# A graph kernel on 8192 nodes: 32x32 transposes on VectorE and one float32 product per tile in place of TensorE transposes and three split products

## The edit

The rows of A in a block and the columns in a tile are picked differently (the nodes are renumbered), so that VectorE can transpose four 32x32 quadrants of a tile at once, from SBUF to SBUF. Quadrant q of the partitions holds the columns of the q-th quarter of a 2048-column range. One float32 matmul per tile takes the place of the three split ones, and ScalarE and VectorE no longer split anything. A chunk of A is now 512 rows x 2048 columns, 4 MB, in two slots instead of four of 1 MB; it is loaded by four DMAs, one for each quadrant of 32 partitions, all issued by SyncE. ScalarE alone sums the rows in pass 0, and a small matmul adds the quadrants. In pass 0 a block `b` also multiplies its transposed tiles by the rows of v1 that are already there (`both`, 4b of the 64 tiles), and pass 1 does only the rest: 2b of its 32 steps are left out in block b, and whole chunks are not loaded where nothing of them is left, so that 40 chunks are loaded in place of 64. Pass 0 and pass 2 load 64 chunks each. Loops over the blocks are unrolled.

```diff
+    SUP = 2048
+    NS = N // SUP
+    CW = SUP // NQ
+    G = IB // Q
+    CSTEPS = CW // (2 * Q)
+    SLOTS = 6
...
+    ORDER = [list(range(NB)), [b for n in range(NB // 2) for b in (n, NB - 1 - n)], list(range(NB))]
+    steps, chunks, first_step, last_step = [], [], [{}, {}, {}], [{}, {}, {}]
+    for phase in range(3):
+        for b in ORDER[phase]:
+            own = b // NS
+            sups = {0: [(own + 1 + n) % NS for n in range(NS)], 1: list(range(own, NS)), 2: list(range(NS))}[phase]
+            first_step[phase][b] = len(steps)
+            for sup in sups:
+                at = 2 * (b % NS) if phase == 1 and sup == own else 0
+                chunks.append((phase, b, sup, len(steps), CSTEPS - at))
+                for pp in range(at, CSTEPS):
+                    both = phase == 0 and 4 * sup + pp // 2 < b
+                    steps.append((phase, b, sup, pp, len(chunks) - 1, both))
+            last_step[phase][b] = len(steps) - 1
+    FRONT = last_step[1][ORDER[1][-1]] + 1
+    FRONT_CHUNKS = steps[FRONT][4]
...
+    def quadrant(t, b, q):
+        sup, k4 = b // NS, b % NS
+        return t[sup * SUP + q * CW:sup * SUP + (q + 1) * CW, :].rearrange(
+            "(t k i) f -> k i t f", k=NS, i=Q)[k4]
+    def chunk_of(b, sup, q):
+        own, k4 = b // NS, b % NS
+        c = sup * SUP + q * CW
+        return adj[own * SUP:(own + 1) * SUP, c:c + CW].rearrange("(g k i) n -> k i g n", k=NS, i=Q)[k4]
...
+        v0 = at("v0", [P, NT, P], f32, 0)
+        z_raw = at("z_raw", [P, N], f32, 0)
+        big1 = at("big1", [P, N], f32, 0)
+        res = at("res", [P, TI, P], f32, 0)
+        v1 = at("v1", [P, NT, P], f32, 32)
+        z_lo = at("z_lo", [P, N], f32r, 32)
+        v3 = at("v3", [P, NT, P], f32, 32)
+        part = at("part", [P, NB, IB], f32, 64)
+        z_hi = at("z_hi", [P, N], f32r, 64)
+        a_nat = [at(f"a_nat{s}", [P, G, CW], f32, 96 + 32 * s) for s in range(2)]
+        big0 = at("big0", [P, N], f32, 128)
+        bigw = [big0, big1]
+        a_t = [at(f"a_t{s}", [P, 2, IB], f32, 160 + 4 * s) for s in range(SLOTS)]
...
+        def load_chunk(eng, n, quadrants):
+            phase, b, sup, _, _ = chunks[n]
+            if n >= 2:
+                before = chunks[n - 2]
+                wait(eng, tr_done, before[3] + before[4])
+                if before[0] == 0:
+                    wait(eng, rs_act, G * (n - 1))
+            for q in quadrants:
+                eng.dma_start(a_nat[n % 2][q * Q:(q + 1) * Q, :, :], chunk_of(b, sup, q)).then_inc(a_in[n % 2], 16)
...
+            load_chunk(sp, 0, range(NQ))
+            load_v0(sp, 1)
+            load_chunk(sp, 1, range(NQ))
+            sp.dma_start(w0_nat, w0).then_inc(w0_in, 16)
+            for i, w in ((1, w1), (2, w2)):
+                sp.dma_start(w_sb[i][:, :], w).then_inc(weights_in, 16)
+            for i, b in enumerate((b0, b1, b2)):
+                sp.dma_start(b_sb[i][:, :], b.partition_broadcast(P)).then_inc(weights_in, 16)
+            load_v0(sp, 3)
...
+            for n in range(2, NS * NB):
+                load_chunk(sp, n, range(NQ))
+                b = n // NS
+                if n % NS == 2 and b > 0:
+                    load_x(b)
+                if n % NS == 3 and b > 0:
+                    save_x1(b - 1)
+            for n in range(NS * NB, FRONT_CHUNKS):
+                load_chunk(sp, n, range(NQ))
+                if n == NS * NB + 2:
+                    save_x1(NB - 1)
+            load_chunk(sp, FRONT_CHUNKS, range(NQ))
...
+            sp.wait_ge(gr_done, NT * JC)
+            for n in range(NS - 1):
+                load_v3(n)
             for s in range(2):
                 save_v3_tile(NT - 2 + s, s)
             for s in range(2):
                 sp.wait_ge(v3_out[s], 16 * (NT // 2))
-            load_piece(XP - 1, v3_dram)
+            load_v3(NS - 1)
             load_res(0)
-            for c in range(SLOTS + 1, NC):
-                load_a(2, 0, c)
-            with sp.Fori(1, NB) as b:
-                for c in range(NC):
-                    load_a(2, b, c)
-                    if c == NC * 3 // 4:
-                        load_res(b)
-                    if c == NC - 1:
-                        save_out(b - 1)
+            for n in range(FRONT_CHUNKS + 2, len(chunks)):
...
-            def evac_hi(phase, b, q):
-                at = b * NP + (phase * STEPS + q)
-                act.wait_ge(tr_done, at + 1)
-                wait(act, mm_done, at - (SPLITS - 1))
-                nc.scalar.activation(a_hi[q % SPLITS][:, :, :], t_ps[q % 2][:, :, :], ACT.Copy).then_inc(hi_done, 1)
...
+            def row_sums(n):
+                phase, b, sup, _, _ = chunks[n]
+                act.wait_ge(a_in[n % 2], 64 * (n // 2 + 1))
+                wait(act, rs_sum, b - 1)
+                for g in range(G):
+                    wait(act, rs_act, G * n + g - 1)
+                    nc.scalar.activation(junks[g % 2], a_nat[n % 2][:, g, :], ACT.Copy,
+                                         accum_out=rparts[b % 2][:, g, n % NS:n % NS + 1]).then_inc(rs_act, 1)
...
-            def evac_lo(phase, b, q):
-                dve.wait_ge(hi_done, b * NP + (phase * STEPS + q + 1))
-                nc.vector.tensor_tensor(a_lo[q % SPLITS][:, :, :], t_ps[q % 2][:, :, :],
-                                        a_hi[q % SPLITS][:, :, :], ALU.subtract).then_inc(lo_done, 1)
...
+            def transposes(g):
+                phase, b, sup, pp, n, both = steps[g]
+                if g == chunks[n][3]:
+                    dve.wait_ge(a_in[n % 2], 64 * (n // 2 + 1))
+                wait(dve, mm_done, g - SLOTS + 1)
+                if g == FRONT:
+                    dve.wait_ge(gr_done, NT * JC)
+                first = Q * (pp // 2) + 2 * P * (pp % 2)
+                cols = a_nat[n % 2][:, :, :].rearrange("p g (m k i) -> p m k g i", k=NS, i=Q)
+                nc.vector.transpose(a_t[g % SLOTS][:, :, :].rearrange("p m (g i) -> p m g i", i=Q),
+                                    cols[:, 2 * (pp % 2):2 * (pp % 2) + 2, pp // 2, :, :]).then_inc(tr_done, 1)
...
-            def transposes(phase, b, q):
-                c = (q // 2) % NC
-                if q % 2 == 0:
-                    pe.wait_ge(a_in[c % SLOTS], b * (16 * NC // SLOTS) + 16 * (phase * NB * NC // SLOTS + q // 2 // SLOTS + 1))
-                wait(pe, lo_done, b * NP + (phase * STEPS + q - 1))
-                for jj in range(2):
-                    col = (q % 2 * 2 + jj) * P
-                    for t in range(TI):
-                        last = nc.tensor.transpose(t_ps[q % 2][:, jj, t * P:(t + 1) * P],
-                                                   a_nat[c % SLOTS][:, t, col:col + P], ident[:, :])
-                last.then_inc(tr_done, 1)
...
-            def multiply(phase, b, p):
-                pe.wait_ge(lo_done, b * NP + (phase * STEPS + p + 1))
-                for jj in range(2):
-                    j = 2 * p + jj
-                    hi, lo = a_hi[p % SPLITS][:, jj, :], a_lo[p % SPLITS][:, jj, :]
-                    nc.tensor.matmul(acc[:, :], v_hi[:, j, :], hi, start=j == 0, stop=False)
-                    nc.tensor.matmul(acc[:, :], v_lo[:, j, :], hi, start=False, stop=False)
-                    last = nc.tensor.matmul(acc[:, :], v_hi[:, j, :], lo, start=False, stop=j == NT - 1)
...
+            def multiply(g):
+                phase, b, sup, pp, n, both = steps[g]
+                j = 2 * (CSTEPS * sup + pp)
+                begins, ends = g == first_step[phase][b], g == last_step[phase][b]
+                pe.wait_ge(tr_done, g + 1)
+                if phase == 0 and b == 0 and pp == 0:
+                    pe.wait_ge(v0_done, n + 1)
+                if phase == 1 or both:
+                    pe.wait_ge(v1_done, 4 * sup + pp // 2 + 1)
+                if phase == 2 and b == 0 and pp == 0:
+                    pe.wait_ge(v3_in[sup], 16)
+                if begins and phase == 0:
+                    wait(pe, u_done, b - 1)
+                if begins and phase == 1:
+                    k = ORDER[1].index(b)
+                    if k < 4:
+                        pe.wait_ge(part_done, NB - 1)
+                        pe.wait_ge(u_done, NB)
+                    else:
+                        pe.wait_ge(epi, epi_at(1, ORDER[1][k - 4], 1))
+                if begins and phase == 2:
+                    wait(pe, u_done, NB + b - 1)
+                to = turn[b] if phase == 1 else acc[b % 2]
+                for m in range(2):
+                    last = nc.tensor.matmul(to, v_of[phase][:, j + m, :], a_t[g % SLOTS][:, m, :],
+                                            start=begins and m == 0, stop=ends and m == 1)
+                if both:
+                    served = [s for s in range(first_step[0][b], last_step[0][b] + 1) if steps[s][5]]
+                    if g == served[0]:
+                        wait(pe, part_done, b - 2)
+                    for m in range(2):
```

(224 more changed lines are left out.)

362 lines of the change are left out of this document (142 added, 220 removed).

## The computation

```python
# x: 8192 x 128, adj (A): 8192 x 8192 float32, W, W1, W2: 128 x 128
Ap = alpha * A;  Ap[i, i] += 1 - alpha
x1 = layernorm(x + relu((1 / Ap.sum(1))[:, None] * Ap @ x @ W.T + b))     # pass 0
d = 1 / sqrt(A.sum(1))
z = leaky_relu(d[:, None] * (A @ (d[:, None] * x1)) @ W1 + b1, 0.1)       # pass 1
d2 = |z_i|^2 + |z_j|^2 - 2 z @ z.T                                        # scores
S = exp(-sqrt(max(d2, 0) + 1e-10) / 2), only the 4 largest of each row
A2 = S + A;  e = 1 / sqrt(A2.sum(1))
out = layernorm(x1 + e[:, None] * (A2 @ (e[:, None] * x1)) @ W2 + b2)     # pass 2
```

## Where the time went without the edit

| | before |
|---|---|
| time, median of 3 | 4769.5 us (4769.14 to 4772.08) |
| span of the profiled execution | 4765.3 us |
| PE busy | 4566.3 us (96%) |
| DVE busy | 3563.6 us (75%) |
| ACT busy | 2528.1 us (53%) |
| POOL busy | 559.6 us (12%) |
| read from memory, written | 843.51 MB, 12.65 MB |

### One profiled run, no edit

One profiled execution on the slowest core, in us unless ns is written; L12 is line 12 of the kernel. 1 busy time (PEld: TensorE's weight loads), 2 busy tenths in 40 slices (PEclk: granted clock), 3 DMA queues, 4 the chain that ended last, 5 costly groups with the idle time before them and its releaser, 6 DMA issues.

```text
span 4765.3 us, 76063 instructions
## 1 busy us (share of the span) xinstructions
PE 4566.3 (96%) x26306; PEld 3881.4 (81%) x26306; DVE 3563.6 (75%) x3321; ACT 2528.1 (53%) x3515; POOL 559.6 (12%) x1074
## 2 busy tenths in 40 slices
PE   8999999999999999999988889888879999999999
PEld 7888888888888888888866767677768888888887
DVE  7888888888755555555579999999996666666665
ACT  6777777767544444444454444444444444444443
POOL 0000000000000000000021111111122222222221
PEclk9999999999999999999999999999999999999999
DMA  7777777777877777777710000000018888888886
GB/s 242 233 228 234 231 229 230 232 233 231 242 229 224 227 228 227 228 224 228 228 58 8 8 8 7 7 8 8 8 55 261 241 247 243 243 248 243 247 241 195
DMA packets 471406, 856.85 MB, mean 180 GB/s; under 512 B 19872, under 2 KB 69920, under 8 KB 471360
## 3 DMA queue, kind: packets, MB, share of 16 engines
q1 hardware_dynamic: 463168, 839.45, 59.2%
q0 software_dynamic: 8192, 16.79, 1.0%
HBM read 843.51 MB, written 12.65 MB: 180 GB/s over the span
## 4 chain that ended last, share of the span: by engine, by line
PE 76%; DVE 13%; issue 4%; DMA 4%; ACT 2%; POOL 1%; SPq 1%; DVEq 0%; POOLq 0%
PE t_ps L802 26%; PE acc L813 14%; PE acc L811 13%; PE acc L812 13%; DVE m L775 6%; DVE i L777 6%; PE t_ps L885 2%; DMA got<-v_scratch,idx 2%; PE t_ps L886 2%; PE t_ps L887 2%; PE t_ps L892 2%; DMA a_nat<-in_adj_dram 1%; ACT big L548 1%; PE h_ps L834 1%; POOL got L442 1%
## 5 line engine op out<-in xcount | busy, mean ns | idle before, releaser
L604 DVE TENSOR_TENSOR a_lo<-t_ps,a_hi 128x1024 fp32r<-128x1024 f32 x1536 | 1880.4, 1224 | 1104.7 <-ACT a_hi L467 1100.1
L467 ACT ACTIVATE a_hi<-t_ps 128x1024 fp32r<-128x1024 f32 x1536 | 1579.1, 1028 | 1611.5 <-PE t_ps L802 1610.1
L802 PEld LDWEIGHTS t_ps<-ident,a_nat 128*128 128x128 f32 x12288 | 1435.4, 140 | 244.8 <-issue 24.2
L802 PE MATMUL t_ps<-ident,a_nat 128*128 128x128 f32 x12288 | 1595.3, 273 | 35.6 <-DMA a_nat<-in_adj_dram 23.5
L811 PE MATMUL acc<-a_hi,v_hi 128*128 128x512 f32 x3072 | 1337.7, 435 | 13.1 <-issue 13.1
L813 PE MATMUL acc<-a_lo,v_hi 128*128 128x512 f32 x3072 | 1221.2, 398 | 0.0
L812 PE MATMUL acc<-a_hi,v_lo 128*128 128x512 f32 x3072 | 1202.5, 391 | 0.0
L548 ACT ACTIVATE big<-t_ps 128x1024 f32<-128x1024 f32 x512 | 519.6, 1027 | 569.1 <-PE t_ps L892 388.4
L813 PEld LDWEIGHTS acc<-a_lo,v_hi 128*128 128x128 f32 x3072 | 576.8, 188 | 132.2
L811 PEld LDWEIGHTS acc<-a_hi,v_hi 128*128 128x128 f32 x3072 | 580.5, 189 | 82.4 <-issue 13.5
L812 PEld LDWEIGHTS acc<-a_hi,v_lo 128*128 128x128 f32 x3072 | 584.2, 190 | 72.2
(11 more groups left out here) (87 smaller groups left out, 1523.7 us busy)
## 6 DMA issues: line engine op xcount, KB each, us to landing
a_nat<-in_adj_dram SPq DMA_DIRECT2D x768, 1024.0 KB, 5.4
term<-in_x_dram SPq DMA_DIRECT2D x16, 256.0 KB, 2.8
x_scratch<-big SPq DMA_DIRECT2D x16, 256.0 KB, 6.1
term<-x_scratch SPq DMA_DIRECT2D x64, 64.0 KB, 1.8
v_scratch<-term SPq DMA_DIRECT2D x64, 64.0 KB, 1.5
big<-x_scratch SPq DMA_DIRECT2D x16, 256.0 KB, 6.4
got<-v_scratch,idx POOLq DMA_INDIRECT x256
out_dram<-y SPq DMA_DIRECT2D x16, 256.0 KB, 6.7
```

Of the source, the lines that this page charges most:

```text
L467: nc.scalar.activation(a_hi[q % SPLITS][:, :, :], t_ps[q % 2][:, :, :], ACT.Copy).then_inc(hi_done, 1)
L604: nc.vector.tensor_tensor(a_lo[q % SPLITS][:, :, :], t_ps[q % 2][:, :, :], a_hi[q % SPLITS][:, :, :], ALU.subtract).then_inc(lo_done, 1)
L802: last = nc.tensor.transpose(t_ps[q % 2][:, jj, t * P:(t + 1) * P], a_nat[c % SLOTS][:, t, col:col + P], ident[:, :])
```

## Timing with the edit

Change in run time: +1.0%.

The changed kernel took 4817.7 us (median, 4805.0 to 4828.8), against 4769.5 us: 1.010 times as long, 95% interval 1.0082 to 1.0118. That is 1.0% slower, where 1.7% faster (4690 us) was forecast.

A forecast was written before the change was run, and what follows sets the result against it. TensorE was taken to bound all three passes before, and loads to become the limit in passes 1 and 2. Pass 0 1400, pass 1 800, pass 2 1280 plus about 60, the rest 1150: 4690 us, range 4200 to 4960.

The forecast's parts named there:

- The product: All three passes, TensorE: one float32 product replaces four transposes and three products per tile, at 0.87 us a tile.
- The transposes: VectorE's transposes: 1.22 us a step of 1.74 us, priced like its old pass over 128x1024, so not the limit.
- The turn from loads to TensorE inside pass 0: Pass 0: blocks 0 to 7 wait for loads at 80 us, the others for TensorE at 95 us on average.
- The loads' 20 us a chunk: Loads writing only 32 partitions: estimated at 5 us a load, 20 us a chunk, the limit in passes 1 and 2.
- The lower bound: Loads: a 4.2 MB chunk takes 14 us at 298 GB/s, the rate expected of DMA engines that are never idle.
- Pass 1: Pass 1: 40 chunks, limited by loads, 800 us.
- the 60 us for the small traffic of pass 2: Pass 2: about 60 us for gathers and stores, on top of 1280 us for its chunks.
- The start, the turn to the scores and the scores: Outside the three passes: scores, turns and start keep the remaining 1150 us.
- Pass 0 after the start: Pass 0: 1400 us, its earlier blocks waiting for loads and its later ones for TensorE.
- Pass 2: Pass 2: 64 chunks, limited by loads, 1280 us, plus about 60 us for gathers and stores.
- The slower one named: Strongest way to end slower: a quadrant load at 5.6 us or more, 22.4 us a chunk, about 5015 us in all.
- The faster one: Loads: if writing 32 partitions costs nothing, 14 us a chunk, the kernel takes about 4000 us.

## Review

### Why the kernel became slower, and where the prediction failed

**The main cause.** TensorE's work did shrink as hoped, but the loads took over as the limit, since each now writes 32 of the 128 partitions, on one queue. Such loads ran at 210 to 216 GB/s with the DMA engines never idle. With loads of the same 1 MB that write all 128 partitions, and nothing else of the work changed in amount, the kernel takes 4122.7 us instead of 4817.7, and pass 1 runs at 309 GB/s. (Those loads put the elements of A in the wrong places, so this measures the loads and is no kernel to use.) It isn't the queue as such: two queues help by 10% (4315.2 us) when one writes partitions 0-63 while the other writes 64-127, and by 2% (4716.4 us) when both write in the same half. It isn't the source either: the two runs with two queues read the same rows of A, and lie 401 us apart. And the old kernel with its loads split by partition, from the same rows as before, went from 4769.3 to 4982.1 us at 224 GB/s (its loads are then also 256 KB each and four times as many). What stays open is the step from 272 GB/s (two queues on two halves) to 309 (wide loads), 192 us of the kernel's time: the wide loads run on one queue and also read 4 rows of A for a partition where the narrow ones read 16, and no run says which of this makes the difference.

**The product: right.** The forecast took one float32 product at 0.87 us a tile from the distance between small float32 matmuls. After the change TensorE does two products of two tiles every 3.43 us where it isn't kept waiting, 0.86 us a tile:

```profile
1300.10 1.88 PE L846 MATMUL t_ps<-a_t,v 128*128 128x512 f32 x4
1301.81 1.88 PE L853 MATMUL t_ps<-a_t,v 128*128 128x512 f32 x4
1303.53 1.88 PE L846 MATMUL t_ps<-a_t,v 128*128 128x512 f32 x4
```

**The transposes: right.** They were priced at 1.22 us a step from VectorE's old subtraction over as many elements, and take 1225 ns each on the page after. Eight of them fill 9.1 us of the 19.6 us of a chunk in pass 1, so they did not set the pace there.

**The turn from loads to TensorE inside pass 0: right, and 28 us short.** The forecast was 80 us a block for blocks 0 to 7 and 95 us on average for the others. The ends of blocks 5, 6, 7 and 8 in the changed kernel, by ScalarE's copies of the accumulator:

```profile
540.39 0.57 ACT L518 ACTIVATE u_sb<-t_ps 128x512 f32<-128x512 f32 x1
624.40 0.60 ACT L518 ACTIVATE u_sb<-t_ps 128x512 f32<-128x512 f32 x1 [1.45 <-PE t_ps L846]
708.76 0.60 ACT L518 ACTIVATE u_sb<-t_ps 128x512 f32<-128x512 f32 x1 [3.38 <-PE t_ps L846]
793.84 0.60 ACT L518 ACTIVATE u_sb<-t_ps 128x512 f32<-128x512 f32 x1 [0.66 <-PE t_ps L846]
```

Blocks 1 to 5 take 80.3 to 80.6 us, blocks 6 and 7 about 84 us, block 8 85.1 us, and they grow to 109.1 us in block 15; blocks 8 to 15 take 97.1 us on average. The same kernel with wide loads has block 8 at 85.1 us too, and its earlier blocks grow block by block with TensorE's work, which includes block 5 at 74.8 us. So narrow loads cost time in the first half of pass 0, in pass 1 and in pass 2, and nothing in the second half of pass 0, where half of the tiles or more are used twice.

**The loads' 20 us a chunk: right, and the largest term.** The forecast had no measurement of a load to 32 partitions. Between a bound of 14 us (298 GB/s) and one of 21.6 us (four old loads, one behind another) it guessed 20, and said so; measured are 20.1 us in the first blocks of pass 0 and 19.6 us in pass 1. That the guess came so close is partly luck. The lower bound was not one: it divided the old rate by the old share of busy time, and the wide loads went past it, with 309 GB/s and 13.3 us a chunk in pass 1. Pass 1 took 785 us where 800 had been forecast. By the rate that the Trainium skill states for 32 partitions ("SBUF — State Buffer", "Door 1: The DMA port swizzle", 189 GB/s at 1 MiB) it would have been 22 us, an estimate. The 210 to 224 GB/s of the runs lie within 4% of the asymptote of about 218 GB/s that the same section gives for partitions 0 to 31 and 0 to 63.

**What failed: the terms around the loads, and with them the sign.** The steps that failed are the start, for which nothing was added, and the 60 us for the small traffic of pass 2. The sum was 4690 us, and the span is 4803 us.
- The start, the turn to the scores and the scores had 1150 us together. They took 58 + 33 + 1120 = 1211 us, 61 more. The turn and the scores are as before (pass 1 of the kernel before ended at 2406 us, by its last copy of the accumulator, and not at 2360, and its first search starts 32 us later), so the start is what was missed. The first product stands at 57.9 us, since the queue that now carries every load brings W in only behind two 4 MB chunks and a quarter of x: TensorE waited 57.6 us for it, where before it had started transposing at 8.7 us and multiplying at 20.3 us. With wide loads that wait was 41.9 us, so about 16 us of it are the slow loads; the rest is put down to the order on the queue, which no run changed alone.

```profile
PE h_ps L918 <- DMA y<-in_L_gnn_W_dram: 57.6, 1, 57.6
```

- Pass 0 after the start had 1400 us and took 1428 us: the first eight blocks took 11 us more than 640, most of it in blocks 6 and 7, and the last eight 17 us more than 760 (97.1 us each against 95).
- Pass 2 had 1280 us for the chunks and 60 us for gathers and stores, and took 1379 us. In that time 291 MB were moved, at 211 GB/s (first line below). About 261 MB of that are A, since only 62 of its 64 chunks, 248 loads, are issued in this stretch (second line) and one more is landing as it begins. The other 30 MB are 16.8 of gathers, 4.2 each of residual rows, output and rows of v3 for the products, and little things; at the same rate they are worth about 142 us, an estimate, in place of 60. A itself comes to about 1237 us in place of 1280, which hides half of the miss. Where the DMA engines have no idle time, small traffic is paid in full.

```profile
DMA packets 159770, 291.06 MB, mean 211 GB/s; under 512 B 9463, under 2 KB 26103, under 8 KB 159735
...
a_nat<-in_adj_dram SPq DMA_DIRECT2D x248, 1024.0 KB, 20.4
```

- Pass 1, 15 us shorter than forecast, gives a little back.

Together that is 61 + 28 + 39 - 15 = 113 us. A forecast gain of 79 us out of terms of 800 to 1400 us was too thin to carry a 0.64 chance of faster.

**The two other ways.** The slower one named, 22.4 us a chunk and 5015 us, did not come; 19.6 us a chunk, which had been forecast, was enough together with the terms above. The faster one, "about 4000 us" if 32 partitions cost nothing, has its nearest measurement in the wide loads, 4122.7 us: with loads at that rate the change would be worth 14%. Of that, a kernel with the right output reached 10% (4315.2 us against 4769.3), with the two halves of the partitions on two queues.

### What to carry to other kernels

When a change makes a pass about twice as cheap for TensorE, work out the loads again, and look at the shape of what they write as well as at the bytes: here the same 1 MB in 2 KB packets moved at 309 GB/s to 128 partitions and at 210 GB/s to 32. If a layout needs one load for each quadrant of the partitions, put the two halves of the partitions on two queues, so that they are written at the same time; here that brought 272 GB/s, and not all of the 309. And when a queue has no idle time left, price the small transfers and the order at its head, too.

### What the runs showed of the hardware that was not expected

Two loads on two queues do not simply take turns. To different halves of the partitions they moved 272 GB/s together in pass 1, against 220 for two queues in one half and 213 for one queue in like stretches. The Trainium skill says of this ("SBUF — State Buffer", "Can I just issue two DMAs to hit both halves?") that the two serialize and gain 6%; the measured gain is 28%, and the measurement decides.

TensorE's granted clock fell where it waited for loads. It is 1.00 in the second half of pass 0 and 0.86 in pass 1 and 0.88 in pass 2 after the change. The weight loads show both levels, 0.43 us apart (2.4 GHz) before a wait of 5.6 us, 0.85 us apart (1.2 GHz) right behind it, and 0.43 us again from 4778.9 us on:

```profile
4768.69 0.19 PEld L846 LDWEIGHTS t_ps<-a_t,v 128*128 128x128 f32 x1 [0.24 <-issue]
4769.12 0.19 PEld L846 LDWEIGHTS t_ps<-a_t,v 128*128 128x128 f32 x1 [0.24 <-issue]
4774.95 0.31 PEld L846 LDWEIGHTS t_ps<-a_t,v 128*128 128x128 f32 x2 [5.64 <-DVE a_t L643]
4775.77 0.34 PEld L846 LDWEIGHTS t_ps<-a_t,v 128*128 128x128 f32 x1 [0.51 <-issue]
4776.62 0.34 PEld L846 LDWEIGHTS t_ps<-a_t,v 128*128 128x128 f32 x1 [0.52 <-issue]
```

No run prices it. It should cost little here, since TensorE waited 603.2 us in all for transposes, most of which waited for loads. Nor is the page's mean of 638 ns a matmul its price: at the full clock the same instructions are shown as 592 ns long and start 0.43 us apart, and the distance is the price.
